# A transformer block on one core: loads and the loop's instruction lists in another order, and the second MLP product from f16 parts

**Trace summary.** One profiled execution on the slowest core, in us unless ns is written; L12 is line 12 of the kernel. 1 busy time (PEld: TensorE's weight loads), 2 busy tenths in 40 slices (PEclk: granted clock), 3 DMA queues, 4 the chain that ended last, 5 costly groups with the idle time before them and its releaser, 6 DMA issues.

```text
span 186.9 us, 3894 instructions
## 1 busy us (share of the span) xinstructions
PE 160.6 (86%) x1483; PEld 90.2 (48%) x1483; DVE 138.2 (74%) x351; ACT 100.8 (54%) x132; POOL 67.9 (36%) x90
## 2 busy tenths in 40 slices
PE   7999669629969988979989979789696999999982
PEld 2534325223424443434534534445353797969682
DVE  4369897566769999699999995999978556944111
ACT  3012040566789797796786976987618413060510
POOL 8203532268219749157174130315260235300000
PEclk9999978975999999999999999999999999999999
DMA  3747389600000000000000000000000000110101
GB/s 87 200 113 238 125 290 342 156 12 0 4 2 0 4 0 0 4 0 4 2 0 4 0 4 0 0 5 0 4 2 0 0 4 0 63 67 0 63 0 63
DMA packets 4595, 8.67 MB, mean 46 GB/s; under 512 B 881, under 2 KB 3131, under 8 KB 4466
## 3 DMA queue, kind: packets, MB, share of 16 engines
q1 hardware_dynamic: 4288, 8.41, 14.8%
q10 hardware_dynamic: 288, 0.01, 0.1%
HBM read 7.21 MB, written 1.21 MB: 45 GB/s over the span
## 4 chain that ended last, share of the span: by engine, by line
PE 34%; DVE 33%; issue 13%; ACT 7%; POOL 6%; DMA 5%; SPq 1%; DVEq 0%; POOLq 0%
PE ps_o L1257 8%; PE ps_o L1152 6%; PE ps_x L1068 5%; DMA lo_row<-in_lo_rows 5%; PE ps_s L1240 5%; DVE o_nrm L860 3%; PE ps_x L1036 3%; ACT pTs L578 3%; PE ps_s L1137 3%; DVE ssum L744 3%; ACT sq L542 2%; DVE o_blk L852 2%; POOL z2s L490 2%; POOL z2s L494 2%; PE ps_x L1075 2%
## 5 line engine op out<-in xcount | busy, mean ns | idle before, releaser
L578 ACT ACTIVATE pTs<-ps_s,escale 128x1024 f32<-128x1024 f32 x64 | 67.5, 1111 | 14.3 <-PE ps_s L1137 14.0
L1152 PE MATMUL ps_o<-pTs,v 128*32 128x256 f32 x512 | 37.5, 399 | 3.3 <-ACT pTs L578 3.2
L1137 PE MATMUL ps_s<-qT,kT 32*128 32x256 f16 x256 | 24.9, 279 | 4.8 <-ACT pTs L578 3.5
L627 ACT ACTIVATE late<-ps_s 120x512 f32<-120x512 f32 (+1 forms) x20 | 11.6, 597 | 23.3 <-PE ps_s L1240 23.3
L1036 PE MATMUL ps_x<-idle_z 128*128 128x512 f16 x75 | 20.7, 437 | 2.7 <-ACT raw L549 1.5
L1152 PEld LDWEIGHTS ps_o<-pTs,v 128*32 128x32 f32 x512 | 13.3, 111 | 17.7 <-issue 8.5
L1257 PE MATMUL ps_o<-w_sb,late 120*128 120x144 f32 (+1 forms) x160 | 20.5, 287 | 0.9 <-ACT late L627 0.7
L1257 PEld LDWEIGHTS ps_o<-w_sb,late 120*128 120x128 f32 (+1 forms) x160 | 19.9, 190 | 1.6 <-ACT late L627 1.2
L370 POOL TENSOR_SCALAR z<-xall,mv,rstd 128x144 f32<-128x144 f32 x14 | 15.7, 1127 | 10.1 <-DVE rstd L1314 6.4
L1240 PE MATMUL ps_s<-late,w1s 110*120 110x512 f16 (+1 forms) x80 | 18.5, 380 | 0.3 <-issue 0.3
L1137 PEld LDWEIGHTS ps_s<-qT,kT 32*128 32x128 f16 x256 | 7.4, 93 | 21.7 <-ACT pTs L578 8.3
(11 more groups left out here) (119 smaller groups left out, 245.7 us busy)
## 6 DMA issues: line engine op xcount, KB each, us to landing
mbc<-mod_rows SPq DMA_DIRECT2D x6, 432.0 KB, 8.5
late<-in_w SPq DMA_DIRECT2D x1, 990.0 KB
xall<-in_x SPq DMA_DIRECT2D x1, 864.0 KB, 4.8
out<-late SPq DMA_DIRECT2D x3, 288.0 KB, 2.2
z2s<-in_w_qkv SPq DMA_DIRECT2D x1, 742.5 KB
mbc<-mod_rows SPq DMA_DIRECT2D x2, 288.0 KB, 7.1
pTs<-in_w_mod SPq DMA_DIRECT2D x1, 486.0 KB
w_sb<-in_w SPq DMA_DIRECT2D x1, 337.5 KB
```

What stands on the lines that cost most here:

```text
L578: nc.scalar.activation(pT[u % NP].rearrange("p g n -> p (g n)"), ps_s[:, 2 * (u % 2):2 * (u % 2) + 2, :].rearrange("p a n -> p (a n)"), AC ...
L627: nc.scalar.activation(hT[k % 2][0:FW[f], f, :], ps_s[0:FW[f], (NF * k + f) % 4, :], ACT.Gelu_apprx_tanh, scale=UNSCALE).then_inc(gelued, 1)
L1137: mm = nc.tensor.matmul(ps_s[:, 2 * (u % 2) + a, half * N:(half + 1) * N], kT[par][rows, j, i * P:(i + 1) * P], qT[par][rows, j, :], start ...
L1152: mm = nc.tensor.matmul(ps_o[SLOT * g:SLOT * (g + 1), 1, (j % 2) * N:(j % 2 + 1) * N], v[par][:, i, h, :], pT[u % NP][:, g, :], start=(i = ...
```

**Timings so far.**

| | us |
|---|---|
| time, median of 3 (lowest, highest) | 187.75 (187.57, 188.26) |
| profiled execution's own time | 188.68 |
| its span | 186.9 |
| busy: PE, DVE, ACT, POOL | 160.6, 138.2, 100.8, 67.9 |
| share of the chain that ended last: PE, DVE, ACT, POOL | 34%, 33%, 7%, 6% |
| same exponential on the chain, two passes of the loop | 85.06 and 97.94 (12.88 apart) |
| in 85 to 100: PE, DVE, ACT, POOL busy of 15 | 13.30, 14.39, 12.35, 8.21 |
| in 150 to 160: PE, DVE, ACT, POOL busy of 10 | 9.76, 6.78, 1.86, 4.95 |
| in 160 to 170: PE, DVE, ACT, POOL busy of 10 | 10.00, 6.52, 2.98, 0.64 |
| granted clock in 20 to 30, 40 to 55, 55 to 130 | 0.83, 0.79, 1.00 of full |

**Reference program.**

```python
mod = swish(c) @ w_mod + b_mod
sh_msa, sc_msa, g_msa, sh_mlp, sc_mlp, g_mlp = split(mod, 6)
xn = ln(x) * (1 + sc_msa) + sh_msa
q, k, v = heads(xn @ w_qkv + b_qkv);  q, k = ln(q) * g_q, ln(k) * g_k
o = softmax(q @ k.T * 9 ** -0.5) @ v
x = x + g_msa * (o @ w_proj + b_proj)
xn2 = ln(x) * (1 + sc_mlp) + sh_mlp
h = gelu(xn2 @ w1 + b1)
out = x + g_mlp * (h @ w2 + b2)
```

**Modification.** At the start, the first two batches of x are loaded ahead of w_qkv. VectorE prepares batch 0 before it centres w_qkv, and the roots for the other batches move behind the first exponential. In the loop the norms and splits of q and k come ahead of the residual and the output's normalisation; the row statistics and the stacking of x go to the end of the pass, and TensorE's transposes move with them. In groups 0 to 2 of the MLP, gelu goes to an f32 tile, ScalarE copies it as f16 (high part), VectorE writes the f16 remainder (low part), and three f16 products replace each f32 one; group 3 stays in f32. The first two hidden tiles of the next group come ahead of a group's output products. The second set of LayerNorm roots moves from ScalarE to GpSimd.

```diff
 @@ SyncE
+            sp.dma_start(xall[:, 0:2], xp[:, 0:2]).then_inc(ld_x, 16)
             sp.dma_start(wq_f, w_qkv).then_inc(ld_wq, 16)
             sp.dma_start(lo_row[:], lo_rows).then_inc(ld_wq, 16)
-            sp.dma_start(xall[:, 0:2], xp[:, 0:2]).then_inc(ld_x, 16)
             sp.dma_start(id32[:], ident).then_inc(ld_id, 16)
-            sp.wait_ge(ld_x, 16)
+            sp.wait_ge(ld_wq, 32)
             sp.dma_start(xall[:, 2:B], xp[:, 2:B]).then_inc(ld_rest, 16)
 @@ GpSimd
+            pool.wait_ge(ld_w, 160)
+            pool.wait_ge(b2_row, 16)
+            nc.gpsimd.tensor_scalar(w2h[:], w2_sb[:], WS, None, ALU.mult).then_inc(w2_made, 1)
...
             modulate2(0)
             gate_projection(B - 1)
             modulate2(1)
+            inverse_roots(0, slice(READY, EARLY))
             modulate2(2)
 @@ ScalarE
             roots(0, prep)
-            x_roots(rest_stats)
...
                 exponentials(n, 0)
                 if first:
+                    x_roots(rest_stats)
                     exponentials(n, 1)
...
-                if not makes:
-                    early_roots(1, slice(READY, EARLY))
...
+                    nc.scalar.activation(h_f[m % 4][0:FW[f]], ps_s[0:FW[f], m % 4, :],
+                                         ACT.Gelu_apprx_tanh, scale=UNSCALE).then_inc(gelued, 1)
+                    act.wait_ge(gelued, m + 1)
...
+                    nc.scalar.activation(hp[k % 2][0:FW[f], 0, f, :], h_f[m % 4][0:FW[f]], ACT.Copy, scale=HS).then_inc(h_high, 1)
 @@ VectorE, start: stats, xt, xm_first, stack(0) now ahead of the work on w_qkv
+            stack(0, prep)
             split_weights()
...
-            shift_first()
-            stack(0, prep)
             xT_out(0, prep)
 @@ VectorE, loop
-                if ahead and not first:
-                    stack(n + 2, prep)
                 if makes:
                     sums(n + 1, prep)
...
                 if not first:
                     blocks(n - 1, 1)
+                if makes:
+                    norm_qk(n + 1, prep)
+                    split_k(n + 1, prep)
+                    split_q(n + 1, prep)
                 if n >= 2:
                     residual(n - 2)
                 if makes:
-                    norm_qk(n + 1, prep)
+                    k_out(n + 1, prep, 1 - par)
+                blocks(n, 0)
+                if makes:
+                    q_out(n + 1, prep, 1 - par)
+                if ahead:
+                    xT_out(n + 2, prep)
                 if not first:
                     normalise(n - 1, 1)
-                if makes:
-                    split_k(n + 1, prep)
-                    split_q(n + 1, prep)
-                if ahead:
-                    xT_out(n + 2, prep)
-                blocks(n, 0)
-                if makes:
-                    k_out(n + 1, prep, 1 - par)
-                    q_out(n + 1, prep, 1 - par)
                 normalise(n, 0)
+                if n >= 2:
+                    statistics(n - 2)
+                if ahead and n + 3 < B:
+                    stack(n + 3, prep)
 @@ VectorE, tail
+            low_part(0, range(0, 2))
             zT_half(1, 0)
+            low_part(0, range(2, 4))
             zT_half(1, 1)
+            low_part(0, range(4, NF))
             standardise2(2)
+            residual(B - 1)
+            statistics(B - 1)
+            aggregate(late_tiles)
+            low_part(1, range(0, 2))
             stack2(2)
...
             roots(2, late_tiles)
+            zT_out(2)
             standardise2(3)
             final(0)
-            zT_out(2)
+            low_part(1, range(2, NF))
             stack2(3)
+            zT_out(3)
             final(1)
...
+            low_part(2, range(0, NF))
             final(2)
             final(3)
 @@ TensorE, loop
                 scores(n, 2, par)
+                values(n, 0, par)
+                scores(n, 3, par)
+                values(n, 1, par)
+                scores(n, 4, par)
                 if makes:
                     qkv_used(n + 1, prep)
+                    transpose_k(n + 1, prep)
+                scores(n, 5, par)
+                values(n, 2, par)
+                values(n, 3, par)
+                if makes:
+                    transpose_q(n + 1, prep)
+                scores(n, 6, par)
...
                     transpose_x(n + 2, prep)
...
 @@ TensorE, tail
+                            nc.tensor.matmul(y, hp[k % 2][0:r, 0, f, tok], w2h[0:r, f, :], start=(f == 0), stop=False)
+                            nc.tensor.matmul(y, hp[k % 2][0:r, 0, f, tok], w2l[0:r, f, :], start=False, stop=False)
+                            mm = nc.tensor.matmul(y, hp[k % 2][0:r, 1, f, tok], w2h[0:r, f, :], start=False, stop=(f == NF - 1))
...
+            mlp_out(0)
             pe.wait_ge(res_dve.sem, res_dve.after(B - 1, "x1"))
             transpose_z(2)
+            hidden(1, range(2, NF))
+            hidden(2, range(0, 2))
             mlp_out(1)
...
+            transpose_z(3)
+            hidden(2, range(2, NF))
+            hidden(3, range(0, 2))
+            mlp_out(2)
+            hidden(3, range(2, NF))
+            mlp_out(3)
```

More of the change, by code:

```diff
@@ L48 @@
 UNSCALE = 1.0 / (XS * WS)
+HS = 2.0 ** 2
+YU = 1.0 / (HS * WS)
 SAFE_BOUND = 60.0
@@ L127, in build @@
         w2_sb = sb("w2_sb", [FT, NF, H])
+        w2h = sb("w2h", [FT, NF, H], F16)
+        w2l = sb("w2l", [FT, NF, H], F16)
         wp_sb = sb("wp_sb", [P, 2, H])
@@ L163, in build @@
         pT = [pTs[:, i, :].rearrange("p (g n) -> p g n", g=4) for i in range(NP)]
+        h_f = [pTs[0:FT, m // 2, m % 2 * 4 * P:(m % 2 + 1) * 4 * P] for m in range(4)]
         wm_sb = pTs[0:HT + 1].rearrange("p i n -> p (i n)")[:, 0:12 * H].rearrange("p (h n) -> p h n", h=2)
@@ L171, in build @@
         xt = sb("xt", [P, I, H])
+        xm_first = sb("xm_first", [P, I, H])
         wpg = [sb(f"wpg{i}", [P, 2, H]) for i in range(2)]
@@ L193, in build @@
         at = 0
-        hT, zT, yo = [], [], []
+        hT, hp, zT, yo = [], [], [], []
         for i in range(2):
             hT.append(late[0:FT, at:at + NF * T * P].rearrange("p (f n) -> p f n", f=NF))
+            hp.append(late[0:FT, at:at + NF * T * P].bitcast(F16).rearrange("p (a f n) -> p a f n", a=2, f=NF))
             at += NF * T * P
@@ L226, in build @@
         w1_made = sem("w1_made")
+        w2_made = sem("w2_made")
+        h_high = sem("h_high")
+        h_low = sem("h_low")
         set_dve = Steps(sem("set_dve"), "eps xs_one c_one c1 c2 c_s gp gneg gabs gmax gsafe ginv gbc "
@@ L494, in modulate2, with inverse_roots @@
                 nc.gpsimd.tensor_tensor(by_batch(z2m), by_batch(z2a), m2(k, B2), ALU.add).then_inc(ln2_mod.sem, 1)
+            def inverse_roots(part, r):
+                pool.wait_ge(stat2, r.stop)
+                nc.gpsimd.tensor_scalar(ly2[:, r], mv2[:, r, 1], EPS, None, ALU.add).then_inc(root_pool, 1)
+                pool.wait_ge(root_pool, 2 * part + 1)
+                nc.gpsimd.tensor_tensor(y2[:, r], ly2[:, r], minus_half[:, 0:r.stop - r.start], ALU.pow).then_inc(root_pool, 1)
             modulate2(0)
@@ L498, in _ @@
             modulate2(1)
+            inverse_roots(0, slice(READY, EARLY))
             modulate2(2)
[L501 to L504, removed]
+            inverse_roots(1, slice(EARLY, B * I))
             modulate2(3)
@@ L624, in _ @@
                     act.wait_ge(hid_pe, NF * k + f + 1)
+                    m = NF * k + f
+                    if k == NB - 1:
+                        act.wait_ge(y_pe, 2 * (k - 1))
+                        nc.scalar.activation(hT[k % 2][0:FW[f], f, :], ps_s[0:FW[f], m % 4, :],
+                                             ACT.Gelu_apprx_tanh, scale=UNSCALE).then_inc(gelued, 1)
+                        continue
+                    if m >= 4:
+                        act.wait_ge(h_low, m - 3)
+                    else:
+                        act.wait_ge(summed, B * U - 2)
+                    nc.scalar.activation(h_f[m % 4][0:FW[f]], ps_s[0:FW[f], m % 4, :],
+                                         ACT.Gelu_apprx_tanh, scale=UNSCALE).then_inc(gelued, 1)
+                    act.wait_ge(gelued, m + 1)
                     if k >= 2:
                         act.wait_ge(y_pe, 2 * (k - 1))
-                    nc.scalar.activation(hT[k % 2][0:FW[f], f, :], ps_s[0:FW[f], (NF * k + f) % 4, :],
-                                         ACT.Gelu_apprx_tanh, scale=UNSCALE).then_inc(gelued, 1)
+                    nc.scalar.activation(hp[k % 2][0:FW[f], 0, f, :], h_f[m % 4][0:FW[f]], ACT.Copy, scale=HS).then_inc(h_high, 1)
         @block.vector
@@ L645, in _ @@
             nc.vector.memset(o_nrm[0][0:SLOT, :, 2 * HD:2 * HD + 1], 1.0).then_inc(o_ones, 1)
-            nc.vector.memset(hT[0][FW[-1]:FW[-1] + 1, NF - 1, :], 1.0).then_inc(h_ones, 1)
+            nc.vector.memset(hp[0][FW[-1]:FW[-1] + 1, 0, NF - 1, :], HS).then_inc(h_ones, 1)
+            nc.vector.memset(hp[0][FW[-1]:FW[-1] + 1, 1, NF - 1, :], 0.0).then_inc(h_ones, 1)
```

(121 more changed lines are left out.)

**After the run.** Change in run time: +3.5%.

The changed kernel takes 194.49 us (median of 10 runs, 193.81 to 198.16) where the kernel before takes 187.80 (187.57 to 188.39): a ratio of 1.0348 with an interval of 1.0316 to 1.038. It is 3.5% slower. Medians and ranges count all runs, while ratios compare a kernel's fast runs with those of the kernel before taken beside them, because some runs (three of these ten) are in a slower state at a lower clock. The profiled execution took 196.18 us (span 194.3) at a mean granted clock of 0.939, where the runs at the median had 0.956; in two stretches of its loop, 85 to 100 and 100 to 115 us, the clock was 0.89.

A forecast was written before the change was run, and what follows sets the result against it. The prediction took VectorE's list to bound the loop, VectorE then the idle products the start's transposes, and TensorE the tail. From 187.75 us it took 4 (loop) and 1.6 (start), added 2 (tail): 184.2 us, between 179.0 and 188.0.

The forecast's parts named there:

- 4 us from the loop: Loop: statistics, normalisation and other work move behind the splits of k and q, saving 4 us in all.
- 1.6 us from the start: Start: earlier transposes of batch 0 save 1.1 us, roots behind the first exponential about 0.5 us more.
- 2 us lost in the tail: Tail: stalls from the remainders outweigh the 3 us from shorter output products, a net loss of about 2 us.
- the f16 products give back 3 us: Tail: a group's output products fall from 5.08 to 4.0 us, so three groups give back 3 us.
- 5 us of TensorE waits in three places: Tail: remainders make TensorE wait about 2 us in group 0 and some 1.5 us each for groups 1 and 2.
- In the tail TensorE sets the pace: Tail: TensorE taken as the limit, with a group's output products at 5.08 us.
- 0.6 us off each of seven passes: Loop: 1.7 us leave a pass's chain but stay in VectorE's list, so 0.6 us is counted per pass.
- 12.3 us at least for a pass of 12.88: Loop: VectorE, busy 14.39 of 15 us, cannot finish a pass in less than about 12.3 us.
- The first transposes waited for the idle products: Start: with x stacked early, batch 0's transposes wait only for 38 idle products ending at 20.36, saving 1.1 us.
- 0.5 us for the roots behind the first exponential: Start: moving roots behind the first exponential saves about 0.5 us.
- The way to a slower kernel: Loop stays at 12.88 us, remainders stall each tail group 2 us or more: 189.5 us; chance of slower 0.17.

**Why the prediction was wrong.**

The prediction said 184.2 us, 2% faster: 4 us from the loop, 1.6 us from the start, and 2 us lost in the tail. Measured were 194.5 us, 3.5% slower. The main cause is the f16 split in the tail, and in it the 15 remainders on VectorE. With the output products put back to f32, and all else as changed, the kernel took 188.03 us (ratio to before 0.9964, 0.992 to 1.0008); with the remainders alone left out, the f16 products and ScalarE's copies kept, it took 0.9816 of the time before (0.9751 to 0.9881). By the ratios of 1.0348 and 0.9964 the split costs 7.2 us where 2 were foreseen, and all the rest (loop, start, order of the tail) gives 0.7 us, not clear of the noise, where 5.6 were. So two steps failed, by about 5 us each.

**The tail: TensorE's waits were counted, VectorE's list was not.** The prediction took TensorE as what sets the pace in the tail. It let the f16 products give back 3 us and charged the remainders with 5 us of TensorE waits in three places, for a net loss of 2 us. The products came out as foreseen: without the remainders the tail, from group 1's first transposes on, ran 3.1 us shorter than with f32 products. The step that failed is the price of the remainders: the tail took 40.4 us without them and 49.0 us with them (42.3 before), so they cost 8.6 us and not 5. The waits themselves were near the forecast. In the changed kernel TensorE waited 3.2 us for a copy of group 1's transposed input and 2.5 us for remainders, as the view of waits of its tail says (what TensorE waited for: us in total, times, longest):

```profile
PE ps_o L1277 <- DVE late L934: 3.2, 1, 3.2
PE ps_o L1322 <- DVE late L1021: 2.5, 6, 1.3
```

That this sum came near is in part luck: 1.98 of the 3.2 us stayed when the remainders were left out, and 1.71 us with f32 products.

The count of waits left out what follows them. Behind the 3.19 us wait, and behind the 1.33 us wait with two of 0.24 us after it, the granted clock fell to 1.2 GHz, and a projection, two hidden tiles and 28 products ran at half speed: about 3.3 us more of TensorE's work. The Trainium skill, "TensorE: Matmul & The Clock Gate", Part 1, says that the clock is set by how busy the array has been lately, with the two levels seen here. The trace agrees: with products of zeros in the two waits the clock stayed at 1.00 from 140 to 180 us. But in that profile the half clock is the smaller part of the loss: with the clock held up the tail was still 47.8 us, only 1.2 us shorter.

**In groups 0 and 1 the two engines changed places.** From 144.6 to 168.7 us of the kernel before, TensorE was busy for 23.8 of 24.1 us and VectorE for 15.3; from 145.6 to 168.7 us of the changed kernel, TensorE was busy for 17.9 of 23.1 us and VectorE for 21.4. "In the tail TensorE sets the pace" held only for the kernel before, and a wait taken away in one place came back in another. Moving group 0's remainders behind the copies cut the first wait from 3.19 to 1.98 us and brought waits of 1.25 and 2.17 us later (ratio 1.029). Moving the second roots back to ScalarE cut it to 1.32 us, and the next one grew from 1.33 to 1.99 us (ratio 1.0346). With the clock held up by the products of zeros, VectorE ran from 144.1 to 167.6 us with one stop of 0.93 us, and the transposes of group 2 waited 1.35 us for it instead of 0.21; the four times lay between 193.0 and 197.3 us, so whether the falls of the clock alone cost measurable time stays open. A remainder took 0.72 us on the mean, not far from the gelu's length that the prediction used; what it had not done is add all 15 to VectorE's list and ask which engine would then be the fuller one.

**The loop: 4 us foreseen, about half a microsecond found.** The prediction took 0.6 us off each of seven passes, because 1.7 us left the chain in front of the splits of q and k and VectorE had little room, 12.3 us at least for a pass of 12.88. The 1.7 us did leave that place, but the work came back on the same chain at the end of the pass, where statistics, stacking, w1's halves (1.27 us) and the low part of w2 (0.82 us) now stand directly in front of the next sum of squares, with which VectorE starts on the next q and k. And part of the gain was only passed on. Before, the normalisation in front of the splits took 0.85 us beside GpSimd's product of q and the gain, and the split of k behind it 0.46 us; now the split of k runs beside that product and takes 0.94 us, and the normalisation, elsewhere, 0.31 us in most passes. The Trainium skill, "GPSIMD Engine Reference", section 1, says that GpSimd's way to SBUF is shared with VectorE and that VectorE's instructions with two SBUF inputs contend for it; the trace agrees for that product, with these four durations. Five passes, from the second sum of squares to the last, took 66.2 us in the profile for 63.7 before. Two of them, at 14.56 and 13.35 us, had the clock fall in them; the kernel with the remainders moved, whose loop is the same, had no such fall there, and its five passes took 63.2 us. With f32 products they took 62.3 us: without w1's or w2's work in it a pass took 11.86 us after the first, so the new order does shorten a pass by 1.0 us where VectorE has the room. That is also less than the least of 12.3 us, which came from a stretch with 1.31 us of w1's work in it. In that kernel's profile the last sum of squares starts 2.5 us earlier than before, start and loop together, and the tail, with a wait of 1.71 us that was not there before, takes 1.2 us of it back. With the loop's lists alone put back the kernel took 1.0287 of the time before (1.0225 to 1.035), which overlaps the changed kernel's 1.0348 (1.0316 to 1.038): as a whole the order's worth was not shown, and why the clock fell in the loop was not tried.

**The start: 1.6 us foreseen, 0.5 us left.** The first transposes waited for the idle products as foreseen and came 0.7 us earlier, 20.79 for 21.51, since 0.72 us of issue follow those products. At the second sum of squares the lead was 0.5 us (52.33 for 52.82); in the six other kernels with this start it lay between 0.1 and 1.2 us. The prediction's 0.5 us for the roots behind the first exponential came from no row, and no run here tries it alone.

**The way to a slower kernel** that the prediction named, a loop that stays at 12.9 us and remainders that stall each group, is close to what happened; it gave it 189.5 us and a chance of 0.17, and left out that VectorE would have no room to make up for a stall, and the half clock behind the stalls.

**What to carry to other kernels.**

Before a change trades TensorE time for passes on other engines, add the new passes to each engine's list for that stretch and see whether TensorE is still the fullest: here 3.1 us of shorter products were bought with 15 passes of 0.72 us on an engine that was already busy for 15.3 of 24.1 us in groups 0 and 1, and it became the fuller one there. A wait of TensorE can be worth more than its length, for the work behind it may run at half clock; but filling the wait gives that time back only where nothing else sets the pace. And work that leaves the front of a full in-order list for its end is still in the cycle, so a loop gains only what the list has as idle time.

**What the runs showed of the hardware that was not expected.**

- The clock fell after a single wait of 3.19 us, and again after waits of 1.33 us and two of 0.24 us between a few products; in the profile with products of zeros in those waits it stayed at 1.00. Behind a wait of 1.98 us in front of the same transposes it fell in one kernel (the projection after it took 2.23 us) and did not fall in another (1.20 us).
- VectorE's subtraction for the split of k (128x288, two inputs in SBUF) took 0.46 us beside GpSimd's scaling of x and 0.94 us beside a product on GpSimd. VectorE's normalisation (128x144, two inputs in SBUF) took 0.31 us and, beside the same product, 0.85 us.
- GpSimd's power on 128x4 values took 1.04 us before and 1.33 or 1.53 us in the changed kernel; why is not shown.
